# Cross-attention with a second attention over the residual: the order of loads, copies and bias in the output stage, and where key maxima are taken

### What does this kernel compute?

```python
# x (2, 2048, 640), ctx (2, 128, 384): 124 text tokens and 4 others (ca); 8 heads of 80
hs = mha(x @ Wq, enc @ Wk, enc @ Wv)            # 2048 queries on 124 keys
ca_q1 = einsum('btc,th->bch', ca, Wq_ca)        # 384 queries ...
ca_hs1 = mha(ca_q1, x, x)                       # ... on the 2048 rows of x
indices = linspace(0, 383, 2048).astype(int64)
ca_hs2 = mha(ca_hs1 @ Wq (rows taken at indices), ca @ Wk_ca, ca @ Wv_ca)   # 4 keys
out = (hs + ca_hs2) @ Wout + b_out + x
```

### Which lines change?

The exponentials' load of tile i+4 is issued when the transposes of tile i+2 are done, ahead of the wait for the result of tile i; the first two such loads come before the loop. GpSimd copies four tiles' columns before its first bias addition, which also waits for the first two head products. The first gathering covers two tiles, not five. In the first stage units 0 to 2 of a tile are taken in its own step, units 3 to 5 in the next. The layouts of `mpart` and `tmp` are turned so that the reductions over them read neighbouring elements. One low half is made before the `aTs` copies, and the first score product waits for less.

```diff
-    early = [n for n, (i, c) in enumerate(pairs) if i < 5]
-    late = [n for n, (i, c) in enumerate(pairs) if i >= 5]
+    early = [n for n, (i, c) in enumerate(pairs) if i < EARLY]      # EARLY = 2
+    late = [n for n, (i, c) in enumerate(pairs) if i >= EARLY]
...
-        mpart = sb("mpart", [P, TILES, CT, SETS, R])
+        mpart = sb("mpart", [P, CT, SETS, R, TILES])
...
-        tmp [P, NH, 2, YW]
+        tmp [P, YW, NH, 2]
...                                               # SyncE, output stage
+                for i in range(2):
+                    sp.wait_ge(pT_ps, b * TILES + i + 1)
+                    load_ex(i + 2)
                 for i in range(TILES):
                     T = b * TILES + i
-                    if i + 2 < TILES:
-                        sp.wait_ge(pT_ps, T + 1)
-                        load_ex(i + 2)
+                    if i + 4 < TILES:
+                        sp.wait_ge(pT_ps, T + 3)
+                        load_ex(i + 4)
                     sp.wait_ge(res_made, T + 1)
                     sp.dma_start(out_rows[T * P:(T + 1) * P, :], res[:, i % 2, :])
                     load_x(b, i + 2)
...                                               # GpSimd, output stage
-                gathered(0)
-                gathered(1)
+                for i in range(4):
+                    gathered(i)
                 pool.wait_ge(bias_in, (b + 1) * 16)
+                pool.wait_ge(oT_ps, b * GROUPS * KT + 2)
                 for i in range(TILES):
                     add_bias(i)
-                    if i + 2 < TILES:
-                        gathered(i + 2)
+                    if i + 4 < TILES:
+                        gathered(i + 4)
...                                               # VectorE, first stage; HERE = 3
+                for n in range(HERE):
+                    unit(0, n)
                 for i in range(1, TILES):
                     least(i - 1, 2)
-                    unit(i - 1, 0)
+                    unit(i - 1, HERE)
                     y_low(i - 1, 1)
                     least(i, 0)
                     g(i)
-                    unit(i - 1, 1)
+                    unit(i - 1, HERE + 1)
                     if i + 1 < TILES:
                         xT(i + 1)
                     y_low(i - 1, 2)
-                    unit(i - 1, 2)
+                    unit(i - 1, HERE + 2)
                     inv(i - 1)
-                    unit(i - 1, 3)
                     least(i, 1)
-                    unit(i - 1, 4)
-                    unit(i - 1, 5)
-                unit(TILES - 1, 0)
+                    for n in range(HERE):
+                        unit(i, n)
                 least(TILES - 1, 2)
-                for n in range(1, UNITS):
+                for n in range(HERE, UNITS):
                     unit(TILES - 1, n)
...
                 y_low(TILES - 1, 1)
+                y_low(TILES - 1, 2)
                 (copies of aTs)
-                y_low(TILES - 1, 2)
...                                               # TensorE, first stage
-                AT = (2, 9, 16, 23, 30, 37)
-                LAST_AT = (1, 6, 11, 16, 21, 26)
+                AT = (3, 12, 21, 35, 39, 43)
...
-                                if at == 27:
+                                if at == 26:
                                     g_stack(i)
-                                if i >= 1 and at in (LAST_AT if i + 1 == TILES else AT):
-                                    unit(i - 1, (LAST_AT if i + 1 == TILES else AT).index(at))
-                                if i + 1 == TILES and at in (37, 42):
-                                    unit(i, (at - 37) // 5)
+                                if i >= 1 and at in AT:
+                                    n = AT.index(at)
+                                    unit(i - 1 if n < HERE else i, (n + HERE) % UNITS)
...
+                for n in range(HERE):
+                    unit(0, n)
                 for i in range(1, TILES):
                     step(i)
-                for n in range(2, UNITS):
+                for n in range(HERE, UNITS):
                     unit(TILES - 1, n)
...
-                    if p < 2:
-                        pe.wait_ge(exp_made, 3 * (b + 1) * TILES)
+                    if p == 0:
+                        pe.wait_ge(exp_made, 3 * (b + 1) * TILES - 2)
+                        pe.wait_ge(yl_made, 2 * (b + 1) * TILES - 2)
+                    elif p == 1:
                         pe.wait_ge(yl_made, 2 * (b + 1) * TILES)
```

More of the change, by code:

```diff
@@ L44 @@
 V_BANK = (6, 2, 6)
+EARLY = 2
+HERE = 3
 LEFT = ({0: (0, 1), 1: (1,)}, {1: (2, 3), 2: (3,)})
@@ L170, in build @@
             pass
-        with (nc.sbuf_tensor("xT_used", [P, H], F32), nc.sbuf_tensor("tmp", [P, NH, 2, YW], F32) as tmp,
+        with (nc.sbuf_tensor("xT_used", [P, H], F32), nc.sbuf_tensor("tmp", [P, YW, NH, 2], F32) as tmp,
               nc.sbuf_tensor("tmp_rest", [P, H - 2 * NH * YW + H], F32), nc.sbuf_tensor("bias", [P, H], F32) as bias):
@@ L463, in gathered @@
                     pool.wait_ge(ex_in[i % 2], (b * GROUPS + i // 2 + 1) * 16)
-                    pool.wait_ge(p2x_made, 2 * b + (1 if i < 5 else 2))
+                    pool.wait_ge(p2x_made, 2 * b + (1 if i < EARLY else 2))
                     nc.gpsimd.tensor_tensor(ex[:, i % 2, :, NK:P], p2x[:, i, :].rearrange("p (h t) -> p h t", h=NH), ones([P, NH, NT], 1),
@@ L689, in unit @@
                     dve.wait_ge(mx_ps, N + 1)
-                    nc.vector.tensor_reduce(mpart[:, i, n // 2, :, 2 * (n % 2):2 * (n % 2) + 2].rearrange("p s k -> p k s"),
+                    nc.vector.tensor_reduce(mpart[:, n // 2, :, 2 * (n % 2):2 * (n % 2) + 2, i].rearrange("p s k -> p k s"),
                                             PS[:, 6 + N % 2, :].rearrange("p (k s n) -> p k s n", k=2, s=SETS), AX.X, ALU.max)\
@@ L733, in _ @@
                     y_low(i - 1, 2)
-                    unit(i - 1, 2)
+                    unit(i - 1, HERE + 2)
                     inv(i - 1)
-                    unit(i - 1, 3)
                     least(i, 1)
-                    unit(i - 1, 4)
-                    unit(i - 1, 5)
-                unit(TILES - 1, 0)
+                    for n in range(HERE):
+                        unit(i, n)
                 least(TILES - 1, 2)
-                for n in range(1, UNITS):
+                for n in range(HERE, UNITS):
                     unit(TILES - 1, n)
                 dve.wait_ge(mx_made, (b + 1) * UNITS_B)
-                nc.vector.tensor_reduce(mraw[:, :], mpart[:, :, :, :, :].rearrange("p i c s r -> p (c s r) i"),
+                nc.vector.tensor_reduce(mraw[:, :], mpart[:, :, :, :, :].rearrange("p c s r i -> p (c s r) i"),
                                         AX.X, ALU.max).then_inc(mraw_made, 1)
@@ L792, in heads_sum @@
                     for half in range(2):
-                        last = nc.vector.tensor_tensor(tmp[:, :, half, :], ps[:, :, half * (YW + 1):half * (YW + 1) + YW],
+                        last = nc.vector.tensor_tensor(tmp[:, :, :, half].rearrange("p d h -> p h d"), ps[:, :, half * (YW + 1):half * (YW + 1) + YW],
                                                        rl[:, c, :].unsqueeze(2).broadcast_to([P, NH, YW]), ALU.mult)
@@ L797, in heads_sum @@
                     nc.vector.tensor_reduce(s2[:, c * NH:(c + 1) * NH, 1:NT],
-                                            tmp[:, :, :, :].rearrange("p h a (q t) -> p q t (h a)", t=NT - 1), AX.X, ALU.add).then_inc(s2_made, 1)
+                                            tmp[:, :, :, :].rearrange("p (q t) h a -> p q t (h a)", t=NT - 1), AX.X, ALU.add).then_inc(s2_made, 1)
                 def soft2(n):
@@ L818, in take_p2x @@
                 def take_p2x(n):
-                    i0, i1 = ((0, 5), (5, TILES))[n]
+                    i0, i1 = ((0, EARLY), (EARLY, TILES))[n]
                     dve.wait_ge(p2x_ps, 2 * b + n + 1)
@@ L1087, in gather @@
                         i, c = pairs[m]
-                        at = (i - 5 * n) * 32
+                        at = (i - EARLY * n) * 32
                         last = mul(PS[:, 3, at:at + 32], sel[:, m, :], p2[:, c, :],
```

### What does the profiler show before the change?

One profiled execution on the slowest core, in us unless ns is written; L12 is line 12 of the kernel. 1 busy time (PEld: TensorE's weight loads), 2 busy tenths in 40 slices (PEclk: granted clock), 3 DMA queues, 4 the chain that ended last, 5 costly groups with the idle time before them and its releaser, 6 DMA issues.

```text
span 1008.7 us, 13214 instructions
## 1 busy us (share of the span) xinstructions
PE 827.5 (82%) x5009; PEld 734.9 (73%) x5009; DVE 527.7 (52%) x979; ACT 384.7 (38%) x1036; POOL 166.8 (17%) x231
## 2 busy tenths in 40 slices
PE   7999999978887776767678999996888766766768
PEld 5879999975555666666677999996555566666668
DVE  2446666667988322222225666776898822222222
ACT  2634444437885211111113444443888411111111
POOL 6027311110000013111111221211000011111111
PEclk9999999998998888888889999998899878889888
DMA  7023231221000122222221222221100012222221
GB/s 264 1 80 102 69 102 69 102 69 63 1 1 14 35 86 101 89 99 84 95 97 56 87 81 90 94 78 68 63 1 1 20 62 94 94 94 94 94 94 53
DMA packets 27254, 74.15 MB, mean 74 GB/s; under 512 B 2732, under 2 KB 4268, under 8 KB 27192
## 3 DMA queue, kind: packets, MB, share of 16 engines
q1 hardware_dynamic: 27192, 73.31, 20.9%
HBM read 46.02 MB, written 27.26 MB: 73 GB/s over the span
## 4 chain that ended last, share of the span: by engine, by line
PE 48%; issue 32%; DVE 8%; POOL 5%; ACT 4%; DMA 2%; SPq 0%; POOLq 0%
PE PS L979 24%; PE PS L953 4%; PE PS L1123 4%; POOL xin L471 4%; DVE e_lo L778 3%; PE PS L1066 3%; ACT e_hi L563 3%; PE PS L1067 2%; PE PS L931 2%; PE PS L1050 2%; PE PS L918 2%; DVE e_hi L772 2%; PE PS L896 1%; DMA ex<-ex_kept 1%; PE PS L1109 1%
## 5 line engine op out<-in xcount | busy, mean ns | idle before, releaser
L979 PE MATMUL PS<-mm_hi,xT_hi 128*128 128x280 f32 (+3 forms) x480 | 159.9, 333 | 5.9 <-ACT aTm L536 4.2
L979 PE MATMUL PS<-mm_hi,xT_lo 128*128 128x280 f32 (+3 forms) x480 | 160.4, 334 | 0.0
L979 PE MATMUL PS<-mm_lo,xT_hi 128*128 128x280 f32 (+3 forms) x480 | 157.3, 328 | 0.0
L690 DVE TENSOR_REDUCE mpart<-PS 128x4 f32<-128x512 f32 x192 | 130.0, 680 | 29.1 <-PE PS L953 27.0
L1099 PE MATMUL PS<-ident,ex 128*128 128x128 f32 x256 | 50.2, 362 | 104.5 <-POOL ex L465 104.5
L778 DVE TENSOR_TENSOR e_lo<-e,e_hi 128x768 fp32r<-128x768 f32 x128 | 121.0, 958 | 23.7 <-ACT e_hi L563 21.1
L1099 PEld LDWEIGHTS PS<-ident,ex 128*128 128x128 f32 x256 | 40.7, 188 | 110.9 <-POOL ex L465 110.9
L826 DVE TENSOR_TENSOR pT_lo<-PS,pT_hi 128x1024 fp32r<-128x1024 f32 x32 | 39.2, 1224 | 154.5 <-ACT pT_hi L583 154.5
L559 ACT ACTIVATE e<-PS 128x768 f32<-128x768 f32 x128 | 104.4, 816 | 31.8 <-PE PS L1050 29.9
L583 ACT ACTIVATE pT_hi<-PS 128x1024 fp32r<-128x1024 f32 x32 | 32.8, 1026 | 206.2 <-PE PS L1099 206.2
L1066 PE MATMUL PS<-e_hi,ybuf 128*49 128x384 f32 x256 | 91.4, 357 | 18.5 <-DVE e_lo L778 15.7
(11 more groups left out here) (127 smaller groups left out, 1447.1 us busy)
## 6 DMA issues: line engine op xcount, KB each, us to landing
xin<-in_x SPq DMA_DIRECT2D x64, 320.0 KB, 3.4
ex_kept<-ex SPq DMA_DIRECT2D x32, 512.0 KB, 2.9
ex<-ex_kept SPq DMA_DIRECT2D x32, 512.0 KB, 4.0
out<-res SPq DMA_DIRECT2D x32, 320.0 KB, 2.3
wq_in<-in_L_xattn_Wq SPq DMA_DIRECT2D x2, 800.0 KB, 9.9
wo_in<-in_L_xattn_Wout SPq DMA_DIRECT2D x1, 1600.0 KB, 7.3
wk_in<-in_L_xattn_Wk SPq DMA_DIRECT2D x1, 960.0 KB, 5.4
wk_in<-in_L_xattn_Wk_ca SPq DMA_DIRECT2D x1, 960.0 KB, 7.4
```

The source lines that it names most:

```text
L690: nc.vector.tensor_reduce(mpart[:, i, n // 2, :, 2 * (n % 2):2 * (n % 2) + 2].rearrange("p s k -> p k s"), PS[:, 6 + N % 2, :].rearrange(" ...
L979: last = mul(PS[:, slot(T, k), p0:p0 + w], l[:, i % 2, j, :], rr[:, m0:m0 + w], start=(j == 0 and n == 0), stop=(n == 2), skip_group_check ...
```

### How long did it take before?

| | before |
|---|---|
| median of three runs | 1008.38 us (1005.32 to 1011.05) |
| the profiled execution's own time | 1010.43 us |
| span of the profile | 1008.7 us |
| mean granted TensorE clock | 0.917 |
| TensorE matmul busy | 827.5 us (82%) |
| VectorE busy | 527.7 us (52%) |
| ScalarE busy | 384.7 us (38%) |
| GpSimd busy | 166.8 us (17%) |
| `ex` loads, issue to landing | 4.0 us, 32 of them |

### Did it help?

Change in run time: -14.2%.

| | before | after |
|---|---|---|
| median of the runs compared | 1009.71 us (1005.32 to 1013.31, 4 runs) | 865.53 us (863.19 to 870.64, 4 runs) |
| span of the profile | 1008.7 us | 863.7 us |
| mean granted TensorE clock | 0.917 | 0.966 |
| TensorE matmul busy | 827.5 us (82%) | 796.6 us (92%) |

The ratio is 0.858, with a 95% interval of 0.853 to 0.863. The kernel is 144.2 us faster where 126 us were forecast, and its time lies 1.5 us under the stated range.

What follows compares the result with a forecast made beforehand. In the output stage TensorE was taken to wait for data, through late loads, and to lose clock after the gaps. The terms 114 + 9 + 6 - 3 = 126 us gave a forecast of 882 us, range 867 to 902 us.

Steps and rivals of the forecast that it cites:

- The main cause: Output stage: TensorE waits 104.5 us in 28 waits because each tile's load stands behind an earlier tile's store.
- four terms of the sum: Whole kernel: 114 us full pairs, 9 us first pairs, 6 us first-stage gains, minus 3 us small waits, 126 us.
- The full pairs: Output stages, six pairs in each of two batches: 25.8 to 16.3 us per pair, 12 x 9.5 = 114 us.
- The first pairs: Start of each output stage: about 6 us gained each, less 1.5 us for the second gathering, 9 us together.
- small waits: Output stage: 3 us set against the gain, for waits on output halves that the gaps hid before.
- The first stages: Before the output stages: the vector operand's 2.7 us waits go and one maximum fewer remains, 6 us in all.
- the lower clock behind the gap: Output stage: an estimated 2 us per pair lost in the transposes and products after the wait.
- The second gathering: First pair of each output stage: its transposes now wait for this gathering, costing 1.5 us.
- the prediction took TensorE for full there: First stage: TensorE already full, so moving the maxima inside the steps changes little.
- The wait of the first score product for the last low half: Change to the score stage: the vector operand's wait, 2.7 us each time, should go with the low halves' order.
- The claim that contiguous sums change little: First stage: making the sums contiguous gains little, since TensorE is already full there.
- The way to a slower kernel: Same-tile maxima stall 32 steps by 1 us or more, GpSimd's order keeps pairs at 25 us: near 1020 us; slower 0.01.

### Why was the prediction right in its cause and wrong in its size?

**The main cause is the place of the exponentials' loads in the queue's program.** Before, each load stood behind the store of an earlier tile's result, so TensorE waited 104.5 us in 28 waits for data that took 4 us to fetch. With that place alone changed the kernel took 874.6 us against 1009.8 us; with everything but it and GpSimd's order it took 1001.0 us. The prediction named this cause, and the waits that it counted as removed came true: it set 7.5 us for each of the twelve full pairs (those between the first and the last of an output stage), 90 us, and 90.7 us were there and went. Over the whole kernel these waits fell from 104.5 to 4.1 us, by 100.4 us. The Trainium skill's page "DMA: Bandwidth & Descriptors", section "Rules for kernel authors", advises to issue a transfer early and wait for it late; the two traces agree: a pair took 25.4 us on average with the late loads and 15.3 us with the early ones.

**What failed is the size of four terms of the sum, 126 us in all where 145.0 us came between the two profiles.** The full pairs were put at 114 us and gave 120.6 us. The first pairs were put at 9 us and gave 11.6 us. The 3 us set against the gain for small waits did not come. The first stages were put at 6 us and gave 13.8 us, less an opening that was 1.1 us longer. These misses are 6.6, 2.6, 3.0 and 6.7 us.

**The pair: the lower clock behind the gap was priced too low.** The time lost to TensorE's lower level (1.2 GHz, a granted clock of 0.5) was set at 2 us a pair, from the transposes' 1.97 against 1.09 us and a guess for the products behind them. A full pair took 25.35 us on average before and 15.31 us after; 7.56 us of the difference are waiting, and 2.5 us are left. In the pair that the prediction read it was more, 3.1 us: 2.7 us from the second transposes to the next head product (7.95 against 5.27 us), and 0.2 us in each of the two other stretches. That pair, at 25.8 us, was also longer than the mean. So the forecast of 16.3 us a pair missed by 1 us, but over twelve pairs the miss is 6.6 us.

That the clock has a price of its own was shown by filling the gap. The kernel with 44 useless products ahead of the second transposes of each pair kept the late loads, had 616 more products and still took 986.8 us against 1009.8 us, with a mean granted clock of 0.970 against 0.917. The Trainium skill's page "TensorE: Matmul & The Clock Gate", section "HAM oscillation — how this bites in real kernels", describes waits for transfers that return the array to the lower rate in every tile; the trace before agrees, with 1.97 us for the transposes behind a 6-us gap, at a granted clock of 0.56 from 405 to 410 us, and 1.09 us behind a 1.4-us gap. The length of the last wait alone doesn't tell the level, though: with the gap filled, a wait of 2.19 us was followed by 3 us at 0.50, and in the changed kernel the transposes of a first pair took 1.97 us behind a wait of 1.10 us.

**The first pairs and the small waits.** The second gathering, which the first pair's transposes now wait for, was put at 1.5 us a pair. With the loads' place alone changed the first pairs took 20.4 us, and with the whole change 22.9 us, so it costs 2.5 us if nothing else makes the difference; what the early loads alone gave in a first pair, 8.0 and 8.6 us, was put at 6 us. The waits for the halves of the outputs did not grow: in the changed kernel a whole pair's transposes and products follow each other with no wait over 0.25 us. Together the output stages gave 132.3 us where 120 us were forecast. Of these, 100.4 us are waiting; the other 32 us are mostly the clock, for which the filled gap alone gave 23 us. How the remaining 9 us divide wasn't measured by itself.

**The first stage: the prediction took TensorE for full there, and it wasn't.** It had read a stretch in which TensorE was busy 49 of 50 us. From 110 to 160 us it was busy 46.98 us before and 50.00 us after. The input transposes had waits of about 1 us, 8 in the kernel before (7.7 us) and 3 in the changed one (2.3 us), a gain of 5.4 us. There were 8 again when the loads' place alone was changed, and 3 when that place and GpSimd's order were put back in the changed kernel, so an edit ahead of the output stage removes them; which one, and what they wait for, stays open. The wait of the first score product for the last low half, 5.5 us, went as forecast, with 0.7 us of a new wait for `aTs` in its place. The maximum over tiles, which holds TensorE up, fell from 1.10 to 0.55 us, once in each batch, 1.1 us. And the wait before the first head product of the first batch fell from 4.6 to 3.3 us, for a reason given in the last section. The rest, about 1 us, is the maximum fewer behind the last step and what a single trace leaves uncertain. The opening's 1.1 us need no edit to explain them: with the loads' place alone changed, where the program is the same up to there, the opening was 1.3 us longer too.

**The claim that contiguous sums change little was wrong of the instruction and right of the time.** Reductions of the same 384 elements went from 1.10 to 0.55 us, but from the first score product to the first head product the batch took 105.9 us before and 105.5 us after.

**The way to a slower kernel did not occur.** Maxima of the same tile did not stall the steps: a steady step took 9.61 us before and 9.62 us after. GpSimd's order did not hold back the residual: the full pairs took 15.3 us with the new order and, with the loads' place alone changed, 15.3 us with the old one.

### What carries over to other kernels?

Read a transfer's wait together with what stands before it in the issuing queue's program: here a 4-us load sat behind a store that needed the end of other work, and moving its issue to the moment when its buffer came free was worth 13% of the kernel. When such a gap is closed, count the gap and also the lower clock behind it, from a stretch of the same instructions that runs at the upper level; a filling with useless products measures this by itself. Take the mean over several repetitions, not one pair: the one used here was longer by 0.5 us than the mean of the twelve. And look at more than one stretch before calling an engine full: the one read here was busy 49 of 50 us, the one before it 47.

### What was not expected of the hardware?

- A VectorE reduction of 128x384 elements to 128x24 took 1.10 us where neighbouring inputs of one result lay 96 bytes apart, and 0.55 us where they lay 4 bytes apart (`mraw`). The sums over `tmp` went from 1.10 to 0.55 us too, while the multiplications that write it, two for each sum, went from 0.35 to 0.48 us. The Trainium skill's page "SBUF — State Buffer", section "Door 1: The DMA port swizzle", speaks of 16-byte lines in the memory, where an access that crosses to another line pays; the first of these pairs agrees.
- A VectorE multiplication of 128x64 elements took 1.44 to 1.60 us in the five cases, over the five traces, in which GpSimd's bias addition of 128x640 was running when it started, and 0.22 to 0.24 us in the other five. In the kernel before, the addition ran from 332.00 to 333.53 us and the multiplication from 332.08 to 333.60 us; in all five cases the multiplication ended 0.07 to 0.09 us behind the addition. With the loads' place and GpSimd's order put back in the changed kernel it took 0.22 us though the bias additions had their old order, so the order alone doesn't decide it, but whether the two meet. TensorE's wait ahead of the first head product was 4.5 to 4.7 us in the five cases and 3.3 us in the others. Why the multiplication waits isn't in the trace, and no run moved the addition alone.
- Loads of the exponentials took 4.0 us from issue to landing before, at 85 GB/s in the stage, and 3.5 us after, at 125 GB/s: denser traffic did not make them slower in the median.
- The changed kernel has the lower clock level once where the kernel before has not: the stretch from 70 to 80 us is at 0.68 after and at 1.00 before. The new place of the maxima isn't the reason: with the loads' place alone changed, and so the old first stage, that stretch is at 0.83, and with the new first stage but the old loads and GpSimd order it is at 1.00. In all of these TensorE waits 2.1 us for `aTm` just ahead of it. No run tells what lowered the clock there.
